# Layer 0's transposed scores one step sooner, a weight's scale and batch 0's outputs moved in VectorE's order

### What does this kernel compute?

```python
x = x + L0_xattn(layernorm(x), ctx_768, q_w, q_b, kv_w, kv_b, proj_w, proj_b)   # softmax(q k^T / 4) v, projected
x = x + L0_ffn(layernorm(x), w_gate, w_up, w_down)       # fp4_linear(silu(gate) * up, w_down)
x = x + L1_xattn(layernorm(x), ctx_768, mask, Wq, Wkv)   # masked queries, no projection
x = x + L1_ffn(layernorm(x), ternary_weight, bias, act_scale)   # 8-bit integers times a ternary weight

def fp4_quant_dequant(x):          # blocks of 16 along the last axis, of inputs and of weights
    scale = jnp.maximum(jnp.max(jnp.abs(xb), axis=-1, keepdims=True) / 6.0, 1e-12)
    xn = xb / scale
    return _GRID[jnp.searchsorted(_MID, jnp.abs(xn))] * jnp.sign(xn) * scale
def fp4_linear(x, w):
    return jnp.einsum('bsk,nk->bsn', fp4_quant_dequant(x), fp4_quant_dequant(w))
```

### What was edited?

Three schedules are written out as tables: which transposed scores, which group of maxima and which values belong to step n. In layer 0 the transposed scores come six steps behind the scores and no longer seven, and the values one step sooner. In layer 1 both stay, and the last group of four pairs of maxima is cut into two groups of two. On ScalarE two pairs of exponentials go ahead of the second weight's magnitudes (`weight_abs(1)`) and a third ahead of `weight_exp(1)`. On VectorE `weight_scale(1)` goes directly behind `weight_amax(1)`, `outputs(0, 0)` ahead of `weight_step(2)`, and the preparation of layer 1's ternary weight and scale ahead of the maxima of step 8. On GpSimd the inverse deviation for batch 0's feed-forward part goes between the two halves of `weight_grid(2)`. TensorE's and ScalarE's programs are reordered to match.

```diff
--- before.py
+++ after.py
@@ -49,12 +49,20 @@
 MAGIC = 1.5 * 2.0 ** 23
 SHARED = 7
 O_BANK = 7
-GROUP = (4, 4)
+GROUPS = (((0, 4), (4, 4), (8, 4), (12, 4)),
+          ((0, 4), (4, 4), (8, 4), (12, 2), (14, 2)))
 
 
 STEP_AT = (1.8, 4.2)
 STEP_EXP = math.log(2.0) / (STEP_AT[1] - STEP_AT[0])
-LAG = (7, 7)
+SHIFTED_AT = ({6: (0,), 7: (1,), 8: (2,), 9: (3,), 10: (4,), 11: (5,), 12: (6,), 13: (7,), 14: (8,), 15: (9,), 16: (10,),
+               17: (11,), 18: (12,), 19: (13,), 20: (14,), 21: (15,)},
+              {7: (0,), 8: (1,), 9: (2,), 10: (3,), 11: (4,), 12: (5,), 13: (6,), 14: (7,), 15: (8,), 16: (9,), 17: (10,),
+               18: (11,), 19: (12,), 20: (13,), 21: (14,), 22: (15,)})
+TURNED_AT = ({5: (0,), 9: (1,), 13: (2,), 17: (3,)},
+             {9: (1,), 13: (2,), 15: (3,), 18: (4,)})
+VALUES_AT = ({9: (0,), 11: (1,), 13: (2,), 15: (3,), 17: (4,), 19: (5,), 21: (6,), 23: (7,)},
+             {10: (0,), 12: (1,), 14: (2,), 16: (3,), 18: (4,), 20: (5,), 22: (6,), 24: (7,)})
 PIECES = 4
 
 
...
@@ -203,6 +212,10 @@
             eng.wait_ge(sem(f"bank_read{at(name) % SHARED}"), at(name) // SHARED + 1)
 
 
+        def group_of(l, n):
+            f = max(f for f, (first, size) in enumerate(GROUPS[l]) if first <= n)
+            return f, n - GROUPS[l][f][0]
+
         rounds = [(l, b) for l in (0, 1) for b in batches]
         round_of = lambda l, b: rounds.index((l, b))
         halves_of = lambda name, rows=P: bank_of(name)[0:rows, :].rearrange("p (c n) -> p c n", c=2)
@@ -294,14 +307,16 @@
                         if t == T - 1:
                             filled(last, name)
 
-            def scores_t(l, b, p, busy=0):
-
+            def scores_t(l, n, busy=0):
+
+                b, p = n // NP, n % NP
+                f, h = group_of(l, n)
                 names = [f"T{l}{b}{2 * p + j}" for j in range(2)]
                 for name in names:
                     take_bank(pe, name)
                 keep_busy(busy, bank_of(names[0]))
-                if p % GROUP[l] == 0:
-                    pe.wait_ge(sem(f"m_stack{l}{b}{p // GROUP[l]}"), 32)
+                if h == 0:
+                    pe.wait_ge(sem(f"m_stack{l}{f}"), 32)
                     pe.wait_ge(sem(f"ones_set{b}"), 1)
                 for c in range(T):
                     for j, name in enumerate(names):
@@ -336,19 +351,17 @@
                     if n % NP == 0:
                         stack_ready(l, n // NP)
                     scores(l, n // NP, n % NP)
-                if (n - 1) % GROUP[l] == 0 and GROUP[l] < n <= B * NP + 1:
-                    p = n - 1 - GROUP[l]
-                    max_t(l, p // NP, p % NP // GROUP[l])
-                m = n - LAG[l]
-                if 0 <= m < B * NP:
-                    scores_t(l, m // NP, m % NP, busy)
-                if m % 2 == 1 and 3 <= m <= B * NP + 1:
-                    values(l, (m - 3) // NP, (m - 3) % NP // 2)
-
-            def max_t(l, b, f):
-                pe.wait_ge(sem(f"m_parts_ready{l}{b}"), f + 1)
-                transpose16(f"M{l}{b}{f}", [m_parts[l][b][:, f, t].rearrange("p j c h -> p (j c h)")
-                                            for t in range(T)], 4 * GROUP[l])
+                for f in TURNED_AT[l].get(n, ()):
+                    max_t(l, f)
+                for m in SHIFTED_AT[l].get(n, ()):
+                    scores_t(l, m, busy)
+                for g in VALUES_AT[l].get(n, ()):
+                    values(l, g // 4, g % 4)
+
+            def max_t(l, f):
+                pe.wait_ge(sem(f"m_parts_ready{l}"), f + 1)
+                transpose16(f"M{l}{f}", [m_parts[l][f][:, t].rearrange("p j c h -> p (j c h)") for t in range(T)],
+                            4 * GROUPS[l][f][1])
 
             def o_rows(l, b, busy=0):
 
@@ -496,30 +509,31 @@
             attend(0, 4)
             features("k11", w_kv1, ctxT[1], (CK, CK))
             attend(0, 5)
+            keep_busy(16)
+            tokens("v11", ctxT[1], w_kv1, (CK, CK), C)
             attend(0, 6)
-            tokens("v11", ctxT[1], w_kv1, (CK, CK), C)
+            attend(0, 7)
             keep_busy(16)
-            attend(0, 7, 16)
             for n in range(8, 12):
                 attend(0, n)
             for n, p, k in ((12, 0, 0), (13, 0, 1), (14, 1, 0), (15, 1, 1)):
                 weight_t(0, p, k)
                 attend(0, n)
+            o_rows(0, 0)
             attend(0, 16)
             attend(0, 17)
-            o_rows(0, 0)
+            project_t(0)
             attend(0, 18)
+            project(0)
             attend(0, 19)
-            project_t(0)
+            weight_t(1, 0, 0)
             attend(0, 20)
-            project(0)
-            for n in (21, 22):
-                weight_t(1, 0, n - 21)
-                attend(0, n)
-            attend(0, 23)
+            weight_t(1, 0, 1)
+            attend(0, 21)
             weight_t(1, 1, 0)
             weight_t(1, 1, 1)
-            attend(0, 24)
+            attend(0, 22)
+            attend(0, 23)
             o_rows(0, 1, 24)
             keep_busy(36)
             input_t(0, 0)
@@ -562,7 +576,7 @@
             scores(1, 0, 5)
             keep_busy(12)
             late_query(1)
-            max_t(1, 0, 0)
+            max_t(1, 0)
             late_query_features(1)
             keep_busy(8)
             attend(1, 6)
@@ -571,10 +585,10 @@
             keep_busy(24)
             attend(1, 8, 8)
             attend(1, 9, 12)
-            for n in range(10, 11 + LAG[1]):
+            for n in range(10, 18):
                 attend(1, n)
             o_rows(1, 0)
-            for n in range(11 + LAG[1], 18 + LAG[1]):
+            for n in range(18, 25):
                 attend(1, n)
             o_rows(1, 1)
             for b in batches:
@@ -628,13 +642,14 @@
                     sp.dma_start(stack["q"][1][row:row + D, :, t * P:(t + 1) * P],
                                  parts["q"][1][:, slot % 2, j, t * P:(t + 1) * P]).then_inc(sem("q1_stack1"), 16)
 
-            def load_max(l, b, f):
-                wait_read(sp, f"M{l}{b}{f}")
-                g = GROUP[l]
+            def load_max(l, f):
+                wait_read(sp, f"M{l}{f}")
+                first, g = GROUPS[l][f]
+                b, p = first // NP, first % NP
                 for j in range(2):
                     row = j * HROW + SROW
-                    sp.dma_start(stack["q"][b][row:row + 2, f * g:(f + 1) * g, :],
-                                 m_T[l][b][j * 2 * g:(j + 1) * 2 * g, f, :]).then_inc(sem(f"m_stack{l}{b}{f}"), 16)
+                    sp.dma_start(stack["q"][b][row:row + 2, p:p + g, :],
+                                 m_T[l][j * 2 * g:(j + 1) * 2 * g, f, :]).then_inc(sem(f"m_stack{l}{f}"), 16)
 
             def store(t, b):
                 wait_read(sp, f"LF{t}{b}")
@@ -655,7 +670,7 @@
             fill_first_query()
             fill_stack("k", 0, 1)
             fill_stack("q", 0, 1)
-            load_max(0, 0, 0)
+            load_max(0, 0)
             sp.wait_ge(sem("down_padded"), 1)
             load("down", nat["down"][:, :, 0:I], w_down.rearrange("(c p) n -> p c n", p=P))
             load("pj", w_pj[:, :, :], proj_w.rearrange("(c p) n -> p c n", p=P))
@@ -666,9 +681,8 @@
             with nc.allow_non_contiguous_dma(reason="256 bytes a sequence"):
                 for b in batches:
                     load(f"m{b}", m_in[b][:, :], mask[b].rearrange("(t p) -> p t", p=P))
-            load_max(0, 0, 1)
-            for f in range(2):
-                load_max(0, 1, f)
+            for f in range(1, 4):
+                load_max(0, f)
             for w, b in (("k", 0), ("k", 1), ("q", 0)):
                 fill_stack(w, 1, b)
             for j in range(2):
@@ -677,12 +691,11 @@
             fill_late(0, 0)
             wait_read(sp, "q110")
             fill_late(0, 1)
-            load_max(1, 0, 0)
+            load_max(1, 0)
             wait_read(sp, "q111")
             fill_late(1, 1)
-            load_max(1, 0, 1)
-            for f in range(NP // GROUP[1]):
-                load_max(1, 1, f)
+            for f in range(1, 5):
+                load_max(1, f)
             for b in batches:
                 for t in range(T):
                     store(t, b)
@@ -793,16 +806,13 @@
 
             def attend(l, n):
 
-                if (n - 1) % GROUP[l] == 0 and GROUP[l] < n <= B * NP + 1:
-                    p = n - 1 - GROUP[l]
-                    copy_max(l, p // NP, p % NP // GROUP[l])
-                m = n - LAG[l]
-                if 0 <= m < B * NP:
+                for f in TURNED_AT[l].get(n, ()):
+                    copy_max(l, f)
+                for m in SHIFTED_AT[l].get(n, ()):
                     exp(l, m // NP, m % NP)
-
-                if m >= 5 and m % 4 == 1:
-                    u = (m - 5) // 4
-                    copy_o(l, u // 2, u % 2)
+                for g in VALUES_AT[l].get(n, ()):
+                    if g % 2 == 1:
+                        copy_o(l, g // 4, g % 4 // 2)
 
```

(75 more changed lines are left out.)

### What does the profiler show before the change?

One profiled execution on the slowest core, in us unless ns is written; L12 is line 12 of the kernel. 1 busy time (PEld: TensorE's weight loads), 2 busy tenths in 40 slices (PEclk: granted clock), 3 DMA queues, 4 the chain that ended last, 5 costly groups with the idle time before them and its releaser, 6 DMA issues.

```text
span 174.6 us, 3408 instructions; the slowest of 8 cores (170.6 to 174.6 us)
## 1 busy us (share of the span) xinstructions
PE 140.8 (81%) x1236; PEld 96.2 (55%) x1236; DVE 128.3 (73%) x272; ACT 80.2 (46%) x154; POOL 61.4 (35%) x86
## 2 busy tenths in 40 slices
PE   5698999792599679989898889997998787885512
PEld 5587766471244336676766567786676544342300
DVE  2273777998997964792998897486969589676593
ACT  2013456216959876922443322523202278778300
POOL 8150345959899979900060031304010000001010
PEclk9969999999569999999999999999999999999955
DMA  3897489167000021110000000006002200000011
GB/s 70 200 248 132 100 189 222 19 134 247 2 2 4 4 62 34 45 49 0 0 0 0 0 6 0 0 7 83 4 0 54 44 2 4 4 2 0 6 60 60
DMA packets 14195, 9.14 MB, mean 52 GB/s; under 512 B 3745, under 2 KB 13729, under 8 KB 14178
## 3 DMA queue, kind: packets, MB, share of 16 engines
q1 hardware_dynamic: 11168, 6.76, 17.2%
q10 hardware_dynamic: 3010, 2.17, 5.5%
HBM read 5.18 MB, written 0.52 MB: 33 GB/s over the span
## 4 chain that ended last, share of the span: by engine, by line
PE 28%; issue 21%; DVE 16%; DMA 11%; POOL 11%; ACT 9%; SPq 2%; DVEq 0%; POOLq 0%; ACTq 0%
PE banks L269 7%; ACT probs L792 5%; DVE negmax L1178 5%; PE banks L464 4%; PE banks L235 4%; DMA q_stack<-m_T 4%; DMA ctxT<-in_ctx 4%; DMA w_kv<-in_L_xattn_Wkv 3%; POOL wf L997 2%; POOL w_grid L1001 2%; POOL w_quantized L1010 2%; POOL wf L983 2%; PE banks L328 2%; PE banks L291 2%; PE banks L309 2%
## 5 line engine op out<-in xcount | busy, mean ns | idle before, releaser
L1178 DVE TENSOR_REDUCE negmax<-banks 128x2 f32<-128x512 f32 x64 | 40.5, 685 | 9.1 <-PE banks L291 9.1
L792 ACT ACTIVATE probs<-banks 128x512 f32<-128x512 f32 x64 | 34.1, 603 | 11.8 <-PE banks L309 11.7
L464 PE MATMUL banks<-ident 128*128 128x128 f16 x336 | 25.0, 236 | 2.1 <-POOL ident L1039 2.0
L464 PEld LDWEIGHTS banks<-ident 128*128 128x128 f16 x336 | 22.4, 106 | 5.3 <-issue 2.6
L269 PE MATMUL banks<-w_gu,f_qT 128*128 128x352 f32 x64 | 20.1, 462 | 0.7 <-ACT f_qT L700 0.7
L328 PE MATMUL banks<-probs,v_aug 128*32 128x256 f32 x256 | 18.0, 400 | 2.0 <-ACT oT L825 1.0
L291 PE MATMUL banks<-k_stack,q_stack 48*128 48x256 f16 x128 | 12.8, 281 | 8.2 <-ACT probs L792 5.0
L269 PEld LDWEIGHTS banks<-w_gu,f_qT 128*128 128x128 f32 x64 | 11.8, 190 | 6.8 <-ACT f_qT L700 1.2
L309 PE MATMUL banks<-q_stack,k_stack 50*128 50x256 f16 x128 | 12.4, 281 | 3.1 <-DMA q_stack<-m_T 1.8
L1022 POOL TENSOR_TENSOR hq<-h_grid,h_scale 128x704 f32<-128x704 f16 x4 | 5.6, 1410 | 25.6 <-DVE h_grid L76 25.6
L966 POOL TENSOR_TENSOR rstd_L<-var_eps_L,minus_half 128x2 f32<-128x2 f32 x2 | 1.4, 696 | 36.5 <-DVE var_eps_L L1099 36.5
(11 more groups left out here) (131 smaller groups left out, 235.2 us busy)
## 6 DMA issues: line engine op xcount, KB each, us to landing
k_stack<-k_parts SPq DMA_DIRECT2D x24, 64.0 KB, 2.7
q_stack<-q_parts SPq DMA_DIRECT2D x14, 64.0 KB, 3.6
nat_gate<-in_L_ffn_w_down SPq DMA_DIRECT2D x1, 704.0 KB, 5.9
nat_gate<-in_L_ffn_w_gate SPq DMA_DIRECT2D x1, 640.0 KB, 5.8
nat_up<-in_L_ffn_w_up ACTq DMA_DIRECT2D x1, 640.0 KB, 6.8
xr<-in_x SPq DMA_DIRECT2D x2, 256.0 KB, 6.8
out<-y SPq DMA_DIRECT2D x4, 128.0 KB, 1.8
ctxT<-in_ctx SPq DMA_DIRECT2D x2, 192.0 KB, 5.3
```

Source lines behind the costliest of these rows:

```text
L464: nc.tensor.matmul(dst[:, 0:P], ident16[:, :], ident16[:, :], start=True, stop=True)
L792: read(nc.scalar.activation(probs[:, h % 8, :], bank_of(name), ACT.Exp, scale=SCALE), name)
L1178: read(nc.vector.tensor_reduce(negmax[l][b][:, :, j, p], bank_of(name).rearrange("p (t k) -> p t k", t=T), AX_X, ALU.max, negate=True), name)
```

### How long did it take before?

| | |
|---|---|
| time, median of 3 runs | 176.63 us (175.46 to 178.23) |
| profiled execution | 176.4 us, span of its slowest core 174.6 us |
| spans of the cores | 170.6 to 174.6 us, granted clock 0.938 to 0.963 |
| TensorE matmuls, busy | 140.8 us (81%) |
| VectorE busy | 128.3 us (73%) |
| ScalarE busy | 80.2 us (46%) |
| GpSimd busy | 61.4 us (35%) |

### What was expected?

VectorE was taken as nearly full, with layer 0's feed-forward waiting for batch 0's projection and TensorE's last batch 1 values. Gains of 2.2 + 0.3 = 2.5 us, plus a little for lower-clock stretches, made 2.8 us: 173.8 us, range 171.0 to 176.8.

### What happened to the run time?

Slower: a run takes 3.3% more time than it did.

The kernel after took 182.06 us (median of 4 runs, 181.22 to 185.63) against 177.43 us of the kernel before on the same chip (175.46 to 178.25): a ratio of 1.033, 95% interval 1.020 to 1.045. It is slower, and the predicted range of 171.0 to 176.8 us missed it. In some executions, whatever the kernel, the cores of one die show a lower clock and the time is some per cent longer; the ratios are of executions without that.

The account below looks back on a forecast made before the run.

Parts of the forecast that it names:

- The earlier exponentials free the banks, and VectorE's maxima end 1.5 to 2 us sooner: Layer 0's attention: two exponential pairs ahead of the magnitudes free shared banks some 3 us sooner; VectorE's gaps yield 1.5 to 2 us.
- Outputs ahead of the third step: the projection's sum 2.8 us sooner, 2.2 of them on TensorE: Batch 0's projection: the step fills VectorE's 4.09 us idle; sum at about 65.2, not 68.0; some 2.2 us reach feed-forward.
- nearly as late: TensorE's values, transposes and fillers before layer 0's feed-forward: their order limits the 2.8 us gain to some 2.2 us.
- the third weight's product is wanted at 85.73 us: Third weight's step on VectorE: it starts no sooner after the change, but its product is wanted only at 85.73.
- Layer 1 gives 0.3 us: Layer 1's smaller last groups: remove ScalarE's 0.59 us wait for the maxima's copy, against one more 0.36 us copy.
- The strongest way to a slower time: TensorE, waiting for the output copy, falls to the lower clock before 5.00 us of gate products: some 181 us; slower 0.07.

### Why was the prediction wrong?

The forecast was 173.8 us, 2.8 us faster; measured were 182.06 us against 177.43 us, slower by 4.6 us.

The main cause, 2.1 of the 3.0 us that the median core lost in the profiles: the way from layer 0's last row maxima to the first transposed input of the feed-forward part became that much longer (18.6 to 20.7 us), where the forecast had it 2.2 us shorter. It grew by two delays on two parallel ways. First, with the transposed scores one step sooner and batch 0's output transposes ahead of them, TensorE waited 1.03 us for ScalarE's copy and 1.88 us for the last maxima's transfer; behind these waits the granted clock was at the lower level (0.66 in the mean from 64 to 69 us), and batch 0's projection took 3.47 us, 2.0 us before. With nothing changed but 40 filler matmuls in these two waits the projection took 2.0 us on all cores, the way 19.3 us, and the ratio to the kernel before fell from 1.033 to 1.007, by more than the 1.4 us of the way (layer 1 was also 0.7 us shorter in that profile). With the scores put back to seven steps the projection took 2.0 us as well. Second, GpSimd was made to take batch 0's inverse deviation between the two halves of the third weight's rounding. It stood 3.97 us for it, and its remaining 7.4 us of work then ran beside VectorE's quantization, whose rounding steps took 1.06 and 0.94 us in place of 0.42. This part alone, put into the kernel before, lengthened the stretch from the projection's sum to the first transposed input from 8.85 to 10.8 us on all eight cores and made that kernel slower, ratio 1.021. Taken out of the kernel after alone, it left the way at 20.7 us, as TensorE's own order was then the longer way. With both delays undone the way was 18.8 us on all cores, within 0.2 us of the kernel before, and 2.0 of the 3.3 us came back that the median core had lost over all executions; the ratio was 1.017 (1.008 to 1.026).

Point by point:

- *The earlier exponentials free the banks, and VectorE's maxima end 1.5 to 2 us sooner.* This step failed. The stall of 3.12 us on TensorE did go, but in its place TensorE waits 1.2 to 2.7 us for the transfer of the second group of maxima and 0.6 to 1.0 us for the third, for which the scores one step sooner leave too little time; with seven steps both waits are gone. The stretch from the second weight's maximum to the last maxima grew from 26.8 to 27.7 us. VectorE's gaps did not close: where they had been up to 0.73 us, the later ones are now 1.20 and 0.58 us, because TensorE's program brings the next scores late, once behind the values and a weight's transposes, once behind transposed scores that had waited 0.78 us for their maxima's transfer. The scale moved forward took 2.1 us in place of 1.2, beside a busy GpSimd. Neither that place alone nor the six steps alone explain the 0.9 us: with each of them undone the stretch was still 27.0 us or more. The forecast's sum of 2.2 and 0.3 us has no term of its own for these 1.5 to 2 us, and does not say how much of them is in the 2.2.
- *Outputs ahead of the third step: the projection's sum 2.8 us sooner, 2.2 of them on TensorE.* This step, the main term of the forecast, failed twice. The projection began 1.0 us sooner behind the last maxima, and then took 1.2 us longer at the lower clock, so that the sum came no sooner. I had put the projection into the sum at its old length. And with the projection at its old length and GpSimd's order put back the sum did come 1.3 us sooner (8.5 us behind the last maxima, before 9.75), yet none of it reached the first transposed input: VectorE waited 1.54 us and not 0.81 for the inverse deviation from GpSimd, and TensorE's own order got to the input at 18.8 us, before 18.6. The forecast called TensorE's order "nearly as late" and still let 2.2 us pass it.
- *What the sum left out.* The change to GpSimd's order was in the diff and had no term. The forecast noted only that the third weight's product is wanted at 85.73 us, 12 us after GpSimd is through with it. That product is not waited for; what counts is which of VectorE's instructions GpSimd runs beside.
- *Layer 1 gives 0.3 us.* The mechanism was right, the wait on ScalarE fell from 0.59 to 0.24 us; the two pieces of layer 1 gave 0.15 and 0.1 us, the first less than the cores differ among themselves (15.1 to 15.6 us before).
- *The strongest way to a slower time*, as forecast, was a low clock from TensorE's wait for the output copy, hitting the gate products: some 181 us. The cause was half of the right one and the victim another. The gate products kept their 5.00 us; the projection ahead of them was slowed. A chance of 0.07 was far too low for it, since the kernel before already lost its clock behind a stall of this kind.

What stays open. In the profiles the median core accounts for 3.0 of the 4.6 us. The rest is the slowest core's: in the profile after it was a core whose layer 1 took 18.0 us from the first transposed scores to the last maxima, 15.1 to 15.8 us on the others, at a granted clock of 0.53 from 144 to 150 us. Such a dip did not occur on any core in the profile of the kernel before, but it did on two cores (16.8 and 17.2 us) of the kernel before with GpSimd's order alone changed, whose TensorE program is the old one. So it does not need layer 1's new groups; what brings it was not found. Nor is the 0.9 us of VectorE's maxima fully split. Two things go with it. One is how long the clock is low within the stretch: in the kernel before seven cores were at the lower clock for 7 or 10 us and took 26.8 us, one for 14 us and took 28.3; after, three cores at 7 us took 27.0 to 27.5, five at 10 to 14 us took 27.5 to 28.2. The other is TensorE's new waits for the transposed maxima, the likely reason why even the three cores at 7 us are 0.2 to 0.7 us above 26.8. No run held the clock up in this stretch, so this is read from the traces and not shown.

On the clock the Trainium skill agrees: its page "TensorE: Matmul & The Clock Gate", section "What's actually happening", has the two levels of 1.2 and 2.4 GHz and lets the engine's recent activity choose between them; the filler matmuls in the two waits, which kept the full clock on all eight cores, fit that. On the second delay the Trainium skill's page "SBUF — State Buffer", section "Who interferes with whom", states that a VectorE instruction with two inputs in SBUF contends with a GpSimd instruction that reads SBUF, and a reduction does not. By that rule, the trace agrees: the rounding steps, with two inputs, went from 0.42 to 1.06 and 0.94 us, and the reduction of 256 elements beside the same GpSimd work stayed at 0.41 us.

### What carries over to other kernels?

Before an instruction is moved ahead on an engine that is off the path, look up when its input is there: an engine that waits in the middle of its queue pushes all its later work forward in time, and that work may then run beside the instructions that do set the end. A matmul stage is priced at the clock that the new waits ahead of it will leave, and filler matmuls in those waits are worth trying in the same change (40 of them brought the projection from 2.8 to 3.5 us back to 2.0 us on six of eight cores here). Where the orders of two or three engines lead to the same instruction and are nearly as long, a gain on one of them is worth nothing until the others are shorter too, and undoing one delay shows little until the other is undone.

### What did the runs show of the hardware?

- Two waits of TensorE of 1.03 and 1.88 us, with 3.5 us of work between them, were followed by the lower clock on six of eight cores (projection 2.8 to 3.5 us) and not on the other two (2.0 us), with the same program.
- A wait of 1.80 us ahead of a transpose, and one of 0.47 us behind it, were followed by the lower clock on five of eight cores: 16 products took 6.70 us and not 5.00. The wait of 0.47 us alone, in the kernel before, left them at 5.00.
- VectorE's two-input steps of 256 elements took 0.42 us alone and up to 1.06 us beside GpSimd's passes, and those passes grew only from 3.53 and 3.33 us to 3.64 and 3.78 us: 0.6 us for GpSimd against 2.0 us in VectorE's stretch.
